# Causal attention: one 256-column masking matmul in rounded fp32 per head in place of two 128-column ones in bf16

### Which function is being tuned?

```python
def _L0_attn_b_ref(x, Wkqv, bkqv, Wp, bp):
    y = jnp.einsum('bnd,hde->bhne', x, Wkqv) + bkqv[None, :, None, :]
    k, q, v = y[..., :Dm], y[..., Dm:2 * Dm], y[..., 2 * Dm:]
    A = jnp.einsum('bhnd,bhmd->bhnm', q, k) / jnp.sqrt(jnp.float32(Dm))
    A = jnp.where(mask[None, None], A, -jnp.inf)      # mask: lower triangle
    A = jax.nn.softmax(A, axis=-1)
    sa = jnp.einsum('bhnm,bhmd->bnhd', A, v).reshape(Bm, Nm, Dm)
    return sa @ Wp + bp
...
x = x + _L0_attn_b_ref(_layernorm(x, axis=-1), Wkqv, bkqv, Wp, bp)
```

### What does the change do?

For each head the two masking matmuls in bf16 go. One matmul in rounded fp32 (fp32r) takes their place after both products: its moving operand is the 128-column triangle read twice, and it writes two stretches of 128 columns, at 0 and at 256, of the head's bank. Only the first product starts the accumulation now. The identity and the triangle are cast to fp32r instead of bf16 at the kernel's start.

```diff
@@ -615,10 +615,11 @@
                     out = ps_s[h % 2]
                     if causal:
                         pe.wait_ge(proj_lo, b * UNITS + h // 2 + 1)
+                        diagonal = out[:, :].rearrange("p (n k) -> p n k", k=SEQ)[:, :, 0:P]
                         pe.matmul(out[:, 0:P], t_hi[p][:, h, 0:P], x_hi[p][:, 0:P], start=True, stop=False)
-                        pe.matmul(out[:, 0:P], ident_bf, causal_bf, start=False, stop=True)
-                        pe.matmul(out[:, P:P + SEQ], t_hi[p][:, h, P:SEQ], x_hi[p][:, :], start=True, stop=False)
-                        last = pe.matmul(out[:, SEQ:SEQ + P], ident_bf, causal_bf, start=False, stop=True)
+                        pe.matmul(out[:, P:P + SEQ], t_hi[p][:, h, P:SEQ], x_hi[p][:, :], start=False, stop=False)
+                        last = pe.matmul(diagonal, ident_r, causal_r.unsqueeze(1).to_broadcast([P, CH, P]),
+                                         start=False, stop=True)
                     else:
                         pe.wait_ge(proj_lo, b * UNITS + 2 + h // 8 + 1)
                         pe.wait_ge(k_spread, HEADS * b + h + 1)
...
-        ones_bf, below_bf, ident_bf, causal_bf = (sb(n, [P, P], BF16) for n in ("ones_bf", "below_bf", "ident_bf", "causal_bf"))
+        ones_bf, below_bf = (sb(n, [P, P], BF16) for n in ("ones_bf", "below_bf"))
+        ident_r, causal_r = (sb(n, [P, P], F32R) for n in ("ident_r", "causal_r"))
...
-            for dst, src in ((ones_bf, cst("ones")), (ident_bf, ident), (below_bf, to_cast[:, 0, :]), (causal_bf, to_cast[:, 1, :])):
+            for dst, src in ((ones_bf, cst("ones")), (ident_r, ident), (below_bf, to_cast[:, 0, :]), (causal_r, to_cast[:, 1, :])):
-        attn = (x_res, mean_var, rstd, stats, cst, ident, ident_bf[:, :], causal_bf[:, :])
+        attn = (x_res, mean_var, rstd, stats, cst, ident, ident_r[:, :], causal_r[:, :])
```

More of the change, by code:

```diff
@@ L135, in layer_norm_stats, with attention @@
                 {"sync": block.sync, "gpsimd": block.gpsimd, "tensor": block.tensor}[name](work[name])
-def attention(nc, kept, causal, x_res, mean_var, rstd, stats, cst, ident, ident_bf, causal_bf, weights, split_w=None,
+def attention(nc, kept, causal, x_res, mean_var, rstd, stats, cst, ident, ident_r, causal_r, weights, split_w=None,
               later=None, ready=None, first=None):
```

### What does the profiler show before the change?

How to read it: one execution, slowest core, us unless ns; L and a number is a source line. 1 busy time by engine, 2 the same in 40 slices (tenths; PEclk the granted TensorE clock), 3 DMA queues, 4 the chain that set the end, 5 groups by cost and what they waited for, 6 DMA issues and landing times. The chain is left out here.

```text
span 867.5 us, 17105 instructions
## 1 busy us (share of the span) xinstructions
PE 707.3 (82%) x5200; PEld 569.5 (66%) x5201; DVE 508.4 (59%) x1383; ACT 369.8 (43%) x841; POOL 340.9 (39%) x492
## 2 busy tenths in 40 slices
PE   1888888888695999992689999999998545999991
PEld 1656666665484888881576876877786344888881
DVE  3767777776374555555655665665653354555554
ACT  5266666665441333332333543544453312333332
POOL 1645555555034666641012222222222114666641
PEclk9679999998855999996669999999999756999996
DMA  8400000000010111113000000000000011111115
GB/s 313 180 1 1 2 0 0 0 0 0 23 36 22 43 47 45 42 38 106 1 2 3 2 2 2 0 1 1 0 1 2 26 32 25 43 47 45 42 35 155
DMA packets 24192, 29.59 MB, mean 34 GB/s; under 512 B 4177, under 2 KB 20178, under 8 KB 23634
## 3 DMA queue, kind: packets, MB, share of 16 engines
q1 hardware_dynamic: 19026, 18.51, 6.6%
q0 software_dynamic: 5120, 10.50, 4.6%
HBM read 20.47 MB, written 8.39 MB: 33 GB/s over the span
## 5 line engine op out<-in xcount | busy, mean ns | idle before, releaser
L375 POOL TENSOR_SCALAR_AFFINE_SELECT cw_probs<-cw_probs 128x256 f32<-128x256 f32 x128 | 52.1, 408 | 179.4 <-ACT cw_probs L417 179.3
L1304 POOL DMA_INDIRECT y_dram<-m_ys,m_dst_row x80 | 78.7, 984 | 69.3 <-DVE m_ys L1254 69.3
L1215 ACT COPY m_hid_t<-m_ps 128x256 f32<-128x256 f32 x80 | 29.8, 372 | 156.0 <-PE m_ps L1174 156.0
L852 POOL DMA_INDIRECT m_xs<-xn_dram,m_src_row x80 | 77.4, 968 | 45.6 <-issue 20.7
L520 DVE TENSOR_REDUCE a_row_max<-a_ps_s 128x2 f32<-128x512 f32 x128 | 85.1, 684 | 16.6 <-PE a_ps_s L626 14.2
L417 ACT ACTIVATE cw_probs<-c_ps_st 128x512 f32<-128x512 f32 (+1 forms) x128 | 62.4, 491 | 70.4 <-PE c_ps_st L578 68.3
L1182 PEld LDWEIGHTS m_ps<-down_w,m_hid_t 128*128 128x128 f32 x640 | 82.8, 191 | 10.8 <-issue 4.6
L1182 PE MATMUL m_ps<-down_w,m_hid_t 128*128 x640 | 85.1, 276 | 1.3 <-DVE m_hid_t L1246 1.3
L357 POOL TENSOR_TENSOR a_k_st<-a_k_all,consts 96x256 fp32r<-96x256 f32 x128 | 73.7, 610 | 29.2 <-DVE a_k_all L508 29.2
L421 ACT ACTIVATE a_probs<-a_ps_st 128x512 f32<-128x512 f32 x128 | 73.2, 597 | 19.3 <-PE a_ps_st L660 17.7
L1246 DVE COPY m_hid_t<-m_ps 128x256 f32<-128x256 f32 x80 | 34.0, 425 | 57.1 <-PE m_ps L1174 57.1
(11 more groups left out here) (237 smaller groups left out, 1880.8 us busy)
## 6 DMA issues: line engine op xcount, KB each, us to landing
m_y<-y_dram SPq DMA_DIRECT2D x16, 256.0 KB, 4.7
gate_lo<-in_gate_w SPq DMA_DIRECT2D x1, 2048.0 KB, 9.8
up_lo<-in_up_w SPq DMA_DIRECT2D x1, 2048.0 KB, 14.2
down_w<-in_down_w SPq DMA_DIRECT2D x1, 2048.0 KB, 18.6
xn_dram<-m_xn SPq DMA_DIRECT2D x8, 256.0 KB, 2.4
m_xs<-xn_dram,m_src_row POOLq DMA_INDIRECT x80, 2.6
y_dram<-m_ys,m_dst_row POOLq DMA_INDIRECT x80, 2.3
cw_probs<-in_c_wqT SPq DMA_DIRECT2D x1, 1024.0 KB
```

The lines of the kernel that those rows point to most:

```text
L375: pool.affine_select(out=diag, in_=diag, compare_op=ALU.is_ge, fill=0.0, base=0, pattern=[[0, 2], [1, P]], channel_multiplier=-1).then_inc ...
L852: pool.indirect_dma_start(out=xs[t % RING][:, :], out_offset=None, in_=xn_dram[:, :], in_offset=bass.IndirectOffsetOnAxis(ap=src_row[:, t: ...
L1304: pool.indirect_dma_start(out=y_dram[:, :], out_offset=bass.IndirectOffsetOnAxis(ap=dst_row[:, t - 2:t - 1], axis=0), in_=ys[(t - 2) % RIN ...
```

### How long did it take before?

| what | value |
|---|---|
| time, median of 3 runs | 870.08 us (868.85 to 870.74) |
| the profiled execution, its time and its span | 869.21 us, 867.5 us |
| busy TensorE, VectorE, ScalarE, GpSimd | 707.3, 508.4, 369.8, 340.9 us |
| mean granted clock of TensorE | 0.893 |
| first scores of the causal layer, first and last start | 423.6 us, 656.1 us |
| row maximum of the diagonal block: 128, VectorE busy and idle before | 36.5 us, 31.4 us |
| the other row maximum: 128, VectorE busy and idle before | 53.0 us, 0.0 us |

### Faster or slower?

Run time stayed within half a per cent, down by 0.31%.

| what | before | after |
|---|---|---|
| time, median of 20 runs | 870.65 us (868.72 to 874.78) | 868.09 us (865.59 to 871.44) |
| the profiled execution, its time and its span | 869.21 us, 867.5 us | 868.77 us, 867.0 us |
| busy TensorE, VectorE, ScalarE, GpSimd | 707.3, 508.4, 369.8, 340.9 us | 706.7, 508.7, 370.0, 341.1 us |
| mean granted clock of TensorE in it | 0.893 | 0.892 |
| first to last wait for the row maxima (below) | 442.03 to 658.02 us | 444.40 to 657.06 us |

The ratio is 0.9969 with a 95% interval of 0.9959 to 0.998: about 2.6 us less, clear of noise, and a little over a third of the 7 us that were forecast. The two profiled executions differ by less, 0.4 us, as the changed one came to the causal layer 2.4 us later; from the first to the last wait of the table it is 3.3 us shorter.

A forecast was written before the change was run, and what follows sets the result against it. The prediction took TensorE to bound the causal attention stage. Of a ceiling of 9.0 to 16.6 us over 128 heads it took the lower, less a quarter, leaving about 7 us saved: 863.0 us, range 859.0 to 867.0.

The forecast's parts named there:

- A head gets 0.07 to 0.13 us cheaper on TensorE: Causal attention heads: 0.55 us becomes 0.48 or 0.42; over 128 heads a ceiling of 9.0 to 16.6 us.
- The return from bf16 to rounded fp32 costs twice per head: Behind both bf16 masks of a head: wide weights aren't loaded behind a short bf16 matmul; next matmul 0.20 instead of 0.12 us.
- A quarter comes off for fp32 neighbours and TensorE's idle time: Off the lower ceiling, 9.0 us: some heads precede plain fp32 matmuls, TensorE idles 2.0 of 35 us; about 7 us left.
- TensorE bounds the stage at a granted clock of 1.00: Causal attention, 555 to 590 us: TensorE busy 33.01 of 35.00 us, VectorE 21.20, so savings come off nearly in full.
- The row maxima are released at about the same distance from the head's start: End of each causal head: release hardly moves, as the mask still comes last; no size given.
- It would be slower if each fp32r weight load stood exposed at 0.19 us: Rival for causal heads: three exposed loads make 0.57 instead of 0.55 us, time 872.6 us; slower given 0.06.

### Why was the prediction wrong?

It forecast 863.0 us, within 859.0 to 867.0, and the changed kernel takes 868.09 us. **The main cause of the shortfall is TensorE's clock: the shorter heads lengthen a wait of TensorE for VectorE's row maxima that comes once per sequence, and behind it the granted clock falls from 1.00 (2.4 GHz) to 0.50 (1.2 GHz) in some sequences. With eight matmuls that nobody needs put into that wait the same kernel takes 862.79 us, 0.9907 of the time before instead of 0.9969.**

- *A head gets 0.07 to 0.13 us cheaper on TensorE; the lower was taken.* Right in size: 0.55 us became 0.47 from the head's first start to the second matmul of the next product.
- *The return from bf16 to rounded fp32 costs twice per head.* Half wrong. Only the mask between the two products cost anything, 0.08 us, as the load of the second product's wide weights began only with that mask, 0.06 us behind the head's first start instead of at it. The return behind the closing mask costs what a 256-column fp32r mask costs in its place: with the one merged mask left in bf16 a head also took 0.47 us.
- *A quarter comes off for fp32 neighbours and TensorE's idle time.* About right: sixteen heads at 0.08 us are 1.28 us, and with the wait filled, so at full clock, a sequence took 29.63 to 29.94 us where it had been 30.66 to 30.81 in the kernel before, 0.9 to 1.1 us less, step by step. Over eight sequences that is 7 to 9 us, and the kernel with the filled wait did come out 8.1 us below the one before it on its chip.
- *TensorE bounds the stage at a granted clock of 1.00, so the saving comes off the end nearly in full.* This is the step that failed. The clock was taken as given, and the change altered what the clock depends on. VectorE takes as long as before for the maxima of the last two heads, 1.73 us from the first of them to the transposes that wait for them all, and TensorE is now through with those heads earlier, so it stands idle for 1.43 to 1.73 us in place of 1.34 to 1.42. Behind three of these waits the profiled execution fell to 0.50, and those sequences took 31.92, 30.47 and 30.38 us, some 3.6 us more than three of 29.7. That is most of the 5.1 us by which the time lies above the forecast; no trace places the rest. That the wait is the reason, and not the lighter heads, was shown from the other side: the kernel before, with one more row maximum of 0.28 us for VectorE per sequence, waited 1.54 to 1.62 us, lost its clock behind three of these waits and took 878.60 instead of 871.54 us.
- *The row maxima are released at about the same distance from the head's start.* About right: by the recorded lengths the closing mask ended 0.54 us behind it and ends 0.51 us behind it now. But nothing was drawn from it for TensorE's wait, which grows when TensorE gets through its heads sooner and the maxima come no sooner.
- *It would be slower if each fp32r weight load stood exposed at 0.19 us.* It did not: fp32r matmuls of 256 columns follow at 0.12 us, loads recorded at 0.19 us included. The sum of this rival was also off: it set three loads, 0.57 us, against the 0.55 us of a stretch that has four steps, where four loads make 0.76 us.

The page "TensorE: Matmul & The Clock Gate" of the Trainium skill tells, in its section "HAM oscillation — how this bites in real kernels", that idle stretches between bursts of matmuls bring TensorE's clock down, so that the next burst starts at half speed. The traces agree that idle time brings it down, with falls behind waits of 1.42 to 1.62 us, and none from 490 to 622 us where filling had cut the idle part to 0.40 to 0.72 us. The waits for a DMA in that section's example are longer, about 3 to 5 us; here the shorter ones were enough in some sequences.

Its section "Weight-path perf modes — Fast Weight Load (FWL) and DoubleRow" has 128 columns of weights that aren't fp32 load about twice as fast. The trace agrees for the bf16 identity, whose loads are recorded at 96 ns; those of the fp32r products take 188 and 201 ns (medians, first and second product).

What stays open is which sequence is hit. In the changed kernel the longest wait, 1.73 us, had no fall behind it, and one of 1.43 us had one; the kernel before had waits of up to 1.42 us and none in its profiled execution, but with one mask per head in bf16 a fall came behind a wait of 1.42 us. And in the kernel before with its waits for the maxima filled, TensorE once stood idle for 1.79 us for a DMA without a fall. So the length of the one wait makes falls more or less likely here, and does not decide them by itself.

### What carries over to other kernels?

A full clock in the profile is a result of how the work is spread, so ask of a change that shortens the busiest engine's work which wait of that engine it lengthens, and look at the clock in the slices behind it. Where such a wait can't be shortened, matmuls with no purpose that fit into it can be worth more than the change: 8 of them, about 1 us per sequence, were worth some 5 us here. And of a narrow instruction between wide ones count what can be loaded behind it, by the distance of starts in the timeline.

### What did the runs show of the hardware?

- A wait of TensorE that grew from 1.34 to 1.54 us, with all its instructions the same, took the clock from 1.00 to 0.50 for stretches of some microseconds behind three of eight such waits and cost 1.0 to 2.4 us in each step that was hit (32.00, 33.20 and 33.41 us against 31.0).
- A matmul that reads its 128 moving columns twice and writes two separate stretches of a bank has the spacing of any other fp32r matmul of 256 columns, 0.12 us.
- A 128-column fp32r product is followed by the next fp32r product after 0.06 us by its start, and the one after that comes 0.17 us later instead of 0.12. This fits a short product that hides only part of the next weights' load (recorded at 0.19 us). The sum, 0.23 us, is that of two products of 256 columns.
